# A decoder layer on eight cores: the place of the count of masked rows in VectorE's order

**Profiler page.** The page is one execution under the profiler, slowest core; times in us unless marked ns, Lnnn a source line. Parts: engine busy times, 40 slices in busy tenths (PEclk is TensorE's granted clock), DMA queues, the critical chain, the costliest instruction groups (busy, mean ns, idle before and its releaser), DMA issues.

```text
span 82.7 us, 1721 instructions; the slowest of 8 cores (80.8 to 82.7 us)
## 1 busy us (share of the span) xinstructions
PE 71.1 (86%) x632; PEld 41.6 (50%) x632; DVE 49.2 (59%) x128; ACT 34.9 (42%) x83; POOL 13.1 (16%) x28
## 2 busy tenths in 40 slices
PE   4986999999999999999999999999999899890000
PEld 1331536825345863746667954263888664630000
DVE  3000164979955965895981314999987396957300
ACT  0420420855973896457341710883994303020000
POOL 4200095088800000000020000002002002021100
PEclk9999999999999999999999999999999999999965
DMA  0698199448600000000000000000000000001000
GB/s 6 188 221 240 60 239 384 139 121 240 273 8 0 0 4 0 8 4 0 0 0 0 0 8 0 0 0 0 0 8 0 8 0 0 0 0 48 16 12 0
DMA packets 2539, 4.62 MB, mean 56 GB/s; under 512 B 459, under 2 KB 1163, under 8 KB 2530
## 3 DMA queue, kind: packets, MB, share of 16 engines
q1 hardware_dynamic: 1650, 3.32, 13.4%
q10 hardware_dynamic: 624, 0.83, 3.7%
q0 software_dynamic: 256, 0.35, 1.7%
HBM read 4.36 MB, written 0.13 MB: 54 GB/s over the span
## 4 chain that ended last, share of the span: by engine, by line
PE 76%; DMA 8%; DVE 5%; issue 2%; POOL 1%; ACT 1%; SPq 0%
PE ps L829 16%; DMA w_k<-in_wk 8%; PE ps L911 5%; PE ps L949 5%; PE ps L1079 5%; PE ps L882 5%; PE ps L893 5%; PE ps L1029 5%; PE ps L874 4%; PE ps L896 3%; PE ps L977 3%; PE ps L884 3%; PE ps L847 2%; PE ps L998 2%; PE ps L1039 2%
## 5 line engine op out<-in xcount | busy, mean ns | idle before, releaser
L470 ACT ACTIVATE probs<-ps,nmax 128x512 f32<-128x512 f32 x16 | 10.8, 684 | 6.7 <-DVE nmax L627 6.7
L829 PE MATMUL ps<-ident_sb,probs 128*128 128x128 f32 x96 | 13.3, 280 | 0.0
L829 PEld LDWEIGHTS ps<-ident_sb,probs 128*128 128x128 f32 x96 | 10.3, 141 | 5.3 <-issue 4.4
L627 DVE TENSOR_REDUCE nmax<-ps 128x1 f32<-128x512 f32 x16 | 10.4, 683 | 1.4 <-PE ps L914 1.4
L480 ACT ACTIVATE pt<-ps 128x512 f32<-128x512 f32 x9 | 5.1, 602 | 3.3 <-PE ps L829 3.3
L513 ACT ACTIVATE probs<-ps,xnmax 128x1024 f32<-128x1024 f32 x4 | 4.5, 1117 | 4.3 <-DVE xnmax L760 4.2
L760 DVE TENSOR_REDUCE xnmax<-ps 128x1 f32<-128x1024 f32 x4 | 4.7, 1219 | 2.6 <-PE ps L1029 2.6
L411 POOL TENSOR_TENSOR rstdT<-rstdT,nhalf 33x1 f32<-33x1 f32 x3 | 1.7, 551 | 27.7 <-DVE rstdT L727 27.7
L411 POOL TENSOR_TENSOR rstdB<-rstdB,nhalf 97x1 f32<-97x1 f32 (+1 forms) x3 | 1.6, 550 | 23.3 <-DVE rstdB L727 23.3
L847 PE MATMUL ps<-xT_sb,w_k 128*128 128x512 f32 x8 | 4.1, 615 | 1.0 <-DMA w_k<-in_wk 0.7
L635 DVE COPY pt<-ps 128x512 f32<-128x512 f32 x7 | 4.8, 684 | 0.1
(11 more groups left out here) (174 smaller groups left out, 116.3 us busy)
## 6 DMA issues: line engine op xcount, KB each, us to landing
w_ffn<-in_wffn SPq DMA_DIRECT2D x1, 768.0 KB, 5.9
ctx_hi<-in_ctxhi SPq DMA_DIRECT2D x1, 512.0 KB, 4.6
xT_sb<-in_xT SPq DMA_DIRECT2D x1, 256.0 KB, 4.3
xT_sb<-in_xT ACTq DMA_DIRECT2D x1, 256.0 KB, 5.9
w_v<-in_wv ACTq DMA_DIRECT2D x1, 256.0 KB, 6.9
w_kvhi<-in_wkvhi SPq DMA_DIRECT2D x1, 256.0 KB, 4.9
ctx_lo<-in_ctxlo SPq DMA_DIRECT2D x1, 256.0 KB, 5.2
w_kvlo<-in_wkvlo SPq DMA_DIRECT2D x1, 256.0 KB, 5.7
```

The costliest lines, as they stand in the source:

```text
L470: act.activation(probs[:, u, c, r, :], bank(("A", u, c), r), ACT.Exp, bias=nmax[:, n:n + 1], accum_out=sums[:, n:n + 1])\
L627: dve.tensor_reduce(nmax[:, n:n + 1], bank(("A", u, c), r), AX, ALU.max, negate=True).then_inc(*up(e))
L829: ins = pe.transpose(b_[:, i * rows:i * rows + rows], src[:, i * P:i * P + P], ident[0:rows, 0:rows])
```

**Old kernel.**

- time, median of 3 runs: 85.38 us (84.86 to 94.35)
- the profiled execution: time: 84.53 us
- its span, slowest core (core 5): 82.7 us
- spans of the eight cores: 80.8 to 82.7 us
- TensorE busy: 71.1 us (86%)
- VectorE busy: 49.2 us (59%)
- ScalarE busy: 34.9 us (42%)
- GpSimd busy: 13.1 us (16%)

**Reference program.**

```python
x = layernorm(x + self_attention(x))              # 2 x 512 x 256, 16 heads of 16, alibi bias
x = layernorm(x + cross_attention(x, ctx, mask))  # ctx 2 x 1024 x 192, 16 heads
x = layernorm(x + ffn(x))                         # sigmoid(xr W_r) * (relu(xk W_k)^2 W_v), token shift

# inside cross_attention: a row where mask is False has all its scores set to one number,
# so its softmax is uniform and its output is the mean of v
attn = where(pad_mask[:, None, :, None], attn, -1e9)
```

**Change tried.** The step `count` (a maximum over 97 mask bytes, then a conversion to an integer, which raises `count_ready`) moves in VectorE's list from the last place to the place after `pev 1 1 0`, ahead of `halves` and `dmT` and the first norm of the tail (`l1a T`). What it computes and waits for is as it was. The register load and the branch of VectorE stay at the end of its list.

```diff
-    pev 1 1 3; inv 1 1; pev 1 1 0; halves; dmT; l1a T; l1b T; pev 1 0 1; l1n T; xvev 0 1; xqev 1 m; qxE m; xmax 0 0 m;
-    xmax 0 1 m; sel B; xmaxE m; xinv 0 m; l1a B; l1b B; xinvE m; xmax 1 0 m; xmax 1 1 m; xevE m; xpev 0 1 0 m; l1n B;
-    l2a B; l2b B; xinv 1 m; xpev 1 1 0 m; l2n B; selX m; mixk B; l2a T; l2b T; mixr B; sq B; l2n T; x2ev T; mixk T;
-    gate B; mixr T; l3b B; sq T; l3n B; gate T; l3b T; l3n T; count
+    pev 1 1 3; inv 1 1; pev 1 1 0; count; halves; dmT; l1a T; l1b T; pev 1 0 1; l1n T; xvev 0 1; xqev 1 m; qxE m; xmax
+    0 0 m; xmax 0 1 m; sel B; xmaxE m; xinv 0 m; l1a B; l1b B; xinvE m; xmax 1 0 m; xmax 1 1 m; xevE m; xpev 0 1 0 m;
+    l1n B; l2a B; l2b B; xinv 1 m; xpev 1 1 0 m; l2n B; selX m; mixk B; l2a T; l2b T; mixr B; sq B; l2n T; x2ev T;
+    mixk T; gate B; mixr T; l3b B; sq T; l3n B; gate T; l3b T; l3n T
```

**Outcome.** The edit saved 3.3% of the run time.

The change makes the kernel faster: the ratio to the kernel before is 0.9666, 95% interval 0.9593 to 0.9738. Of 85.38 us that is 2.85 us (2.2 to 3.5 us). The median over four executions of the changed kernel, 87.6 us, holds two of 92 us in which one die ran at a lower clock (0.83); the ratios, here and in the experiments, leave out such disturbed executions, the profiled one of 83.02 us too, and go by the others (82.07 to 82.53 us here), while the times in us given for the experiments are medians over all four.

What follows compares the result with a forecast made beforehand. The prediction took the engines' branches after VectorE's late count, not the last store, to set the kernel's end. From 85.38 us it took off 0.7 us, mostly 0.33 us of count plus part of the rest: 84.7 us, range 83.6 to 85.6 us.

Steps and rivals of the forecast that it cites:

- the end of the kernel before is set by the branches and not by the last store: End of the kernel: last store issued at 77.25 us, span ends at 82.7 us, so the branches seem to set the end.
- 0.33 us of count: VectorE's last stretch loses 0.33 us for certain; ahead of the first norm, 1.9 us of slack swallows the count.
- The slower kernel of 85.7 us: Count ahead of the first norm delays evictions of banks TensorE needs, and the end gains nothing: 85.7 us.
- the gain is 0.7 us: Whole gain at the kernel's end: 0.7 us, mostly VectorE's 0.33 us and a part of the rest.
- a part of the rest: Share of gain beyond 0.33 us at the end, if fetches slow each other or another engine is late; up to about 2 us.
- VectorE's branch for the likely last one: End of the kernel: if VectorE branches last, after its last norm, the gain is 0.33 us.
- the less likely case: End of the kernel: fetches that come together slow each other or another engine is late; gain up to about 2 us.
- the distance between two bursts of transfers: Upper limit of the gain at the end: from the burst up to 78.6 us to that at 79.6 to 80.6 us, about 2 us.
- the second burst: After the last store, 25 GB/s between 79.6 and 80.6 us, read as engines fetching code behind their branch.

**Why the prediction was wrong.**

**The main cause.** The kernel before ended with TensorE's taken branch over its rare part: 3.98 us on the slowest core, 3.3 to 4.0 us over the eight, begun only when VectorE had written its count behind the last norm. With the count early the branch takes as long, but begins 2.5 us before the last norm and is over before the last output store has landed, which then sets the end. The tail, the time from the end of the last norm to the end of the span, fell from 5.30 to 1.95 us, and the kernel became 3.3% faster (2.6 to 4.1%), 2.85 us of 85.38. With the count early but TensorE alone held back until after the last norm, only 1.2% of gain was left and the tail was 5.05 us. With the count in its old place but TensorE's rare part cut to four steps, the branch took 0.22 us, the tail 2.24 us, and the kernel was 4.5% faster (4.0 to 5.1%).

**That the end of the kernel before is set by the branches and not by the last store: right.** SyncE had seen its store land at 78.9 us, and the span ended at 82.7 us. It was one branch of the four: ScalarE, GpSimd and VectorE needed 0.05 to 0.07 us for theirs.

**That 0.33 us of count leave VectorE's last stretch and cost nothing in their new place: right, and small.** The slack between the first norm and TensorE's use of it shrank by 0.33 us, from 1.88 to 1.55 us. The slower kernel of 85.7 us, by late evictions, did not come. The 0.33 us alone is about what was left of the tail's gain when TensorE was held back: 0.25 us.

**That the gain is 0.7 us, "mostly 0.33 and a part of the rest": here the prediction failed.** It took VectorE's branch for the likely last one and gave another late engine only a part of its weight. But VectorE was through at 79.1 us and TensorE at 82.5 us. The size of a branch was never read. The views that list busy work leave branches, register loads and drains out, so the chain of waits ended at the count; the view by source line showed the 3.98 us. What the prediction added to the count's 0.33 us for an earlier branch was 0.37 us; the tail became 3.35 us shorter, so that term was worth about 3.0 us. The mechanism stood in the prediction as the less likely case, and its price was missing.

**That the gain can be at most the distance between two bursts of transfers, about 2 us: too low.** The bursts were 33 GB/s up to 78.6 us, the last store, and 25 GB/s between 79.6 and 80.6 us. A burst marks when data move, not when the engine goes on: TensorE's branch ran from 78.44 to 82.42 us. The room was from TensorE's drain at 82.5 us down to the next engine's at 79.1 us, 3.4 us.

**That the second burst is code fetched behind a branch: right.** The trace of the kernel before has, on its slowest core, one packet of 16 KB on the instruction queue q8 from 79.90 to 81.00 us, within TensorE's branch; the branch ends 1.4 us after the packet. It is so on all eight cores of each of the five kernels with the full rare part: the packet begins 0.9 to 1.5 us into the branch, and the branch ends 1.3 to 1.5 us after it. With the rare part cut to four steps there is no such packet in the tail on any core. The page of the kernel before counts for its instruction queues,

```profile
q8 instruction: 6, 0.10, 0.5%
q14 instruction: 3, 0.02, 0.1%
```

and the page with the short rare part this:

```profile
q8 instruction: 5, 0.08, 0.5%
q14 instruction: 2, 0.02, 0.1%
```

The packet that q8 has less is this one. The one that q14 has less is not: it holds 8 KB, came at 79.66 us in the kernel before, and comes only after the end of the span with the short rare part.

The Trainium skill, Runtime: NRT & Kernel Launch, section Instruction fetch mechanics, states that a taken branch whose target lies outside the two pages held "forces a DMA fetch of the target page before execution can continue". The trace agrees: 3.98 us with the fetch, 0.22 us without. That fetch is not the whole price, as the packet moved for 1.1 us of the 3.98; what fills the time before and after it is not shown. The Trainium skill, Advanced Engine Details and Errata, section Control Flow Timing, puts a compare-and-branch at about 108 ns. None measured here took that: 45 to 72 ns on ScalarE, GpSimd and VectorE, 223 ns and 3,977 ns on TensorE, and the measurements decide.

**What to carry to other kernels.**

A branch that skips a large cold part can itself be a long instruction, as TensorE's was here with 3.3 to 4.1 us, and an engine that does nothing else at the end can be the one that ends the kernel. Compute what decides the branch as early as its inputs allow, so that each engine branches when its own work is done; it is enough that the branch ends before the last store lands. When the span ends well behind the last busy row, list the sequencers' instructions (loads, branches, drains) of each engine there before any size is guessed, and read which drain comes last.

**What the runs showed that was not expected.**

The price of TensorE's taken branch over the full rare part was 3.32 to 4.06 us on the cores of the two kernels, whether it ran alone (with the count early) or together with three others (before). ScalarE, GpSimd and VectorE also jump over rare parts and took 0.05, 0.06 and 0.07 us. Why only TensorE's is long was not tried: only its rare part was shortened.

VectorE loads the number while its last norm still runs: in the kernel after, on core 5, the register load starts at 78.8 us beside the norm of 78.77 us. With the count as last step it could not, as it had to wait for its own result.

On one core of the profile after, core 4, SyncE passed its wait for the stores only at 80.9 us, with the other engines through by 78.4 us, and the tail was 4.05 us where the seven others had 1.92 to 1.96 us. Data still moved there until 79.9 us, at 3 GB/s. Once the branch is hidden, the landing of one store shows in the end; why it was late there was not tried.
